# Decoder block on one core: self-attention slots in array quarters, transposes first, split attended products, and GpSimd side tasks behind the low parts

## The diff under test

In stage A a slot's attended products become 64x64 quarters in two halves, over banks 6 and 7, with the scores, in quarters too, between them. The blocks of a slot rotate over banks 2, 6 and 3; the transposes use bank 3. Block 1 (k) of a slot goes to bank 6 and waits for the attended product of the slot before to be converted (`a_oi`). VectorE converts the two score tiles first and the attended product (`a_out`) after them; ScalarE's Sign of the attended product stands behind those of the scores. `project_out` moves behind the v block. The first three slots of stage B follow suit. TensorE's loop over groups in stage A and GpSimd's in stage B are unrolled, and GpSimd waits for `b_olo` before its side tasks in stage B.

```diff
-    t_ps = banks[6]
+    t_ps = banks[3]
-    first_qk_ps, first_v_ps = banks[2], banks[3]
+    a_ps = (banks[2], banks[6], banks[3])
...
# GpSimd, b_slot
                 if merging and s in (4, 5, 6, 7):
+                    wait(pool, b_olo, NP * g + s - LAG)
                     merged_low(s - 4)
                 if not (first and s == 0):
                     b_weights(NP * g + s - 1, (s - 1) % 2)
+                wait(pool, b_olo, NP * g + s - LAG + 1)
-            with pool.Fori(2, G) as g:
+            for g in range(2, G):
...
# TensorE
             def a_block_free(g, m):
-                if m < 2:
-                    wait(pe, ln_lo, 2 * g + 1 + m)
-                else:
-                    wait(pe, a_ri, BLOCKS * g + m - 1)
+                s, kind = m // 3, m % 3
+                n = NP * g + s
+                if kind == 0 and s == 0:
+                    wait(pe, ln_lo, 2 * g + 1)
+                elif kind < 2 or n < LAG:
+                    wait(pe, a_ri, BLOCKS * g + m - 2)
+                if kind == 1:
+                    wait(pe, a_oi, n - LAG)
+                if kind == 2:
+                    wait(pe, a_aT, n - LAG + 1)
...
+            def quarters_of(n, p, step, done):
+                for b in range(2):
+                    for keys in range(2):
+                        side = keys ^ step
+                        for hh in range(2):
+                            h0 = (2 * p + hh) * DH
+                            at = slice(keys * DH, (keys + 1) * DH)
+                            last = pe.matmul(o_pair[hh * DH:(hh + 1) * DH, side, b * P:(b + 1) * P],
+                                             v_sb[at, 2 * side + b, h0:h0 + DH], aT_sb[at, GB * hh + 2 * side + b, :],
+                                             start=step == 0 and b == 0, stop=step == 1, skip_group_check=True)
+                last.then_inc(done, 1)
+
+            def a_attend(n, p, v_count, step):
+                if step == 0:
+                    wait(pe, a_aT, n + 1)
+                    wait(pe, a_fx, v_count)
+                    wait(pe, a_oi, n)
+                else:
+                    wait(pe, a_half, n + 1)
+                quarters_of(n, p, step, (a_half, a_av)[step])
...
+            def score_quarters(s, done):
+                for b in range(GB):
+                    for rows in range(2):
+                        for hh in range(2):
+                            at = b * P + rows * DH
+                            last = pe.matmul(s_ps[hh][rows * DH:(rows + 1) * DH, b * P:(b + 1) * P],
+                                             q_sb[hh * DH:(hh + 1) * DH, s % 2, at:at + DH],
+                                             k_sb[hh * DH:(hh + 1) * DH, s % 2, b * P:(b + 1) * P],
+                                             start=True, stop=True)
+                            if b == GB - 1 and rows == 1:
+                                last.then_inc(done, 1)
...
# TensorE, a_slot
                 if lagged:
+                    if s == 0:
+                        wait(pe, ln_lo, 2 * g + 2)
+                    else:
+                        wait(pe, a_ri, BLOCKS * g + 3 * s)
                     a_transpose(n - LAG, (s - LAG) % 2)
...
-                project(range(GB) if s < NP - 1 else (0, 1, 2))
                 a_rows(g, s)
+                if not (first and s <= LAG):
+                    ...
+                    project_out(n - LAG - 1, p, a_olo, a_pj, (wp_hi, wp_lo), (a_z, 2 * g))
                 if s == NP - 1:
-                    project((3,))
+                    normed_T(g + 1, lambda: wait(pe, a_ri, BLOCKS * (g + 1)))
                 if lagged:
-                    a_attend(n - LAG, p, BLOCKS * gg + 6 * (p // 2) + 6)
-                if s == NP - 1:
-                    normed_T(g + 1, lambda: wait(pe, a_ri, BLOCKS * (g + 1)))
+                    wait(pe, a_ri, BLOCKS * g + 3 * s + 2)
+                    a_attend(n - LAG, p, v_count, 0)
                 a_scores(n, s, BLOCKS * g + 3 * s + 2)
+                if lagged:
+                    a_attend(n - LAG, p, v_count, 1)
...
-            with pe.Fori(1, G) as g:
+            for g in range(1, G):
...
# ScalarE, a_slot
                 if not (first and s <= LAG):
+                    a_out_high(n - LAG - 1)
                     sign_of(g, 3 * s)
...
-                if lagged:
-                    a_out_sign(n - LAG)
-                if lagged:
-                    a_out_high(n - LAG)
                 for i in range(2):
                     ...
                     nc.scalar.activation(s_sgn[:, i, :], s_ps[i][:, :], ACT.Sign).then_inc(a_ssgn, 1)
+                if lagged:
+                    a_out_sign(n - LAG)
...
# VectorE, a_slot
-                if lagged:
-                    a_out(n - LAG)
                 clipped(g, 3 * s + 2, v_rows(s), ri[:, s % 2, :].rearrange("p (a c) -> p a c", a=2), 1.0)
...
-                if lagged:
-                    a_out_low(n - LAG)
                 for i in range(2):
                     wait(dve, a_ssgn, 2 * n + i + 1)
                     V.scalar_tensor_tensor(si[:, i, :], s_sgn[:, i, :], -0.5, s_ps[i][:, :], ALU.mult,
                                            ALU.add).then_inc(a_si, 1)
+                if lagged:
+                    a_out(n - LAG)
                 if not (first and s < LAG):
                     limited(n)
+                if lagged:
+                    a_out_low(n - LAG)
```

More of the change, by code:

```diff
@@ L189, in build @@
     b_pT, b_av, b_ohi, b_olo, b_pj = (sem(n) for n in ("b_pT", "b_av", "b_ohi", "b_olo", "b_pj"))
-    b_half, b_raw = sem("b_half"), sem("b_raw")
+    b_half, b_raw, a_half = sem("b_half"), sem("b_raw"), sem("a_half")
     b_z, b_xb, b_x = sem("b_z"), sem("b_xb"), sem("b_x")
@@ L582, in keep_busy @@
                 for _ in range(count):
-                    pe.matmul(t_ps[:, :], s_sgn[:, 0, 0:P], s_sgn[:, 0, :], start=True, stop=True)
+                    pe.matmul(o_ps[:, :], s_sgn[:, 0, 0:P], s_sgn[:, 0, :], start=True, stop=True)
             keep_busy(20)
@@ L609, in a_block @@
                         wait(pe, ln_lo, 2 * g + 2)
-                    last = split3(proj_ps[m % 2][:, :], [w[:, kt, :] for w in weights],
+                    last = split3(a_ps[m % 3][:, :], [w[:, kt, :] for w in weights],
                                   [t[:, kt, :] for t in (xnT_hi, xnT_lo)], kt == 0, kt == KD - 1)
@@ L619, in a_rows @@
                     for kt in range(KD):
-                        last = split3(proj_ps[m % 2][:, i * QW:(i + 1) * QW],
+                        last = split3(a_ps[2][:, i * QW:(i + 1) * QW],
                                       [t[:, kt, b * P:(b + 1) * P] for t in (xnT_hi, xnT_lo)],
@@ L632, in a_transpose, with a_last_attend @@
                 last.then_inc(a_T, 1)
-            def a_attend(n, p, v_count):
+            def quarters_of(n, p, step, done):
[17 more added lines that the diff above has]
+                quarters_of(n, p, step, (a_half, a_av)[step])
+            def a_last_attend(n, p, v_count):
                 wait(pe, a_aT, n + 1)
@@ L660, in a_scores @@
                 wait(pe, a_si, 2 * n)
[L662 to L669, removed]
+                score_quarters(s, a_S)
             def a_slot(g, s, first=False):
@@ L700, in a_slot @@
                 a_rows(g, s)
+                if not (first and s <= LAG):
+                    p = (s - LAG - 1) % NP
+                    if first:
+                        wait(pe, w_lo, low_count("p", p // 2))
+                    project_out(n - LAG - 1, p, a_olo, a_pj, (wp_hi, wp_lo), (a_z, 2 * g))
                 if s == NP - 1:
-                    project((3,))
+                    normed_T(g + 1, lambda: wait(pe, a_ri, BLOCKS * (g + 1)))
                 if lagged:
@@ L705, in a_slot @@
                     gg = g if s >= LAG else g - 1
-                    a_attend(n - LAG, p, BLOCKS * gg + 6 * (p // 2) + 6)
-                if s == NP - 1:
-                    normed_T(g + 1, lambda: wait(pe, a_ri, BLOCKS * (g + 1)))
+                    v_count = BLOCKS * gg + 6 * (p // 2) + 6
+                    wait(pe, a_ri, BLOCKS * g + 3 * s + 2)
+                    a_attend(n - LAG, p, v_count, 0)
                 if first and s < LAG:
@@ L732, in b_block @@
                 if what == "q":
-                    out_ = first_qk_ps if opens_b(g, s) else q_ps
+                    out_ = a_ps[0] if opens_b(g, s) else q_ps
                     wait(pe, ln_lo, 2 * (G + g) + 2)
                     if opens_b(g, s):
-                        wait(pe, b_k, n)
+                        wait(pe, b_q, n)
                     else:
@@ L744, in b_block @@
                 elif what == "k":
-                    out_ = first_qk_ps if opens_b(g, s) else k_ps
+                    out_ = a_ps[1] if opens_b(g, s) else k_ps
                     if opens_b(g, s):
-                        wait(pe, b_q, n + 1)
+                        wait(pe, a_oi, NP * G + s - LAG)
                     elif n == LAG:
```

(107 more changed lines are left out.)

## The program it belongs to

```python
def make_fxp(x):                      # SCALE = 4096, EPS = 1 / SCALE
    return jnp.trunc(jnp.clip(x, -(8 - EPS), 8 - EPS) * SCALE) / SCALE
# self-attention on layernorm(x): 16 heads of 64
qkv = jnp.einsum('bnd,ed->bne', x, w_qkv)
q, k, v = (make_fxp(tohd(t)) for t in jnp.split(qkv, 3, axis=-1))
dots = make_fxp(jnp.einsum('bhnd,bhmd->bhnm', q, k) * scale)
attn = make_fxp(jax.nn.softmax(dots, axis=-1))
out  = make_fxp(jnp.einsum('bhnm,bhmd->bhnd', attn, v))
out  = make_fxp(jnp.einsum('bne,de->bnd', out_rows, w_proj) + b_proj)
...
x = x + self_attention(layernorm(x))
x = x + cross_attention(layernorm(x), ctx)     # the same 16 heads, no rounding
x = x + ffn(layernorm(x))
```

## Baseline

| what | value |
|---|---|
| time, median of 3 runs | 640.26 us (638.61 to 640.27) |
| profiled execution: time / span | 640.28 / 638.1 us |
| PE busy | 627.1 us (98%) |
| PEld (weight loads) busy | 551.3 us (86%) |
| DVE busy | 513.1 us (80%) |
| ACT busy | 429.5 us (67%) |
| POOL busy | 351.9 us (55%) |
| window 163 to 231 us (stage A): PE / DVE / ACT / POOL busy | 67.97 / 59.61 / 56.40 / 44.37 of 68 us |
| window 320 to 373 us (stage B): PE busy | 53.00 of 53 us |
| granted TensorE clock | 1.00 in all these windows |

### Profiler output for the unedited kernel

The page is one execution under the profiler, slowest core; times in us unless marked ns, Lnnn a source line. Parts: engine busy times, 40 slices in busy tenths (PEclk is TensorE's granted clock), DMA queues, the critical chain, the costliest instruction groups (busy, mean ns, idle before and its releaser), DMA issues.

```text
span 638.1 us, 17839 instructions
## 1 busy us (share of the span) xinstructions
PE 627.1 (98%) x6261; PEld 551.3 (86%) x6261; DVE 513.1 (80%) x976; ACT 429.5 (67%) x1486; POOL 351.9 (55%) x742
## 2 busy tenths in 40 slices
PE   8999999999999999999999998999999999999998
PEld 5788888888888888888998888989998888888987
DVE  6888799988998889877787788776777759788765
ACT  4788788888887888887566775665666644434432
POOL 4898476756676566865697685557465433010000
PEclk9999999999999999999999999999999999999999
DMA  7944000000000000031100000000000000000001
GB/s 224 401 177 191 1 2 2 2 1 0 0 0 0 0 1 0 16 133 67 49 18 2 3 3 17 3 3 3 1 2 3 2 2 2 2 33 25 9 33 34
DMA packets 10018, 23.34 MB, mean 37 GB/s; under 512 B 1618, under 2 KB 6018, under 8 KB 9058
## 3 DMA queue, kind: packets, MB, share of 16 engines
q1 hardware_dynamic: 7794, 14.63, 6.6%
q0 software_dynamic: 1440, 7.08, 3.1%
q10 hardware_dynamic: 720, 0.79, 0.4%
HBM read 20.40 MB, written 2.10 MB: 35 GB/s over the span
## 4 chain that ended last, share of the span: by engine, by line
PE 88%; DVE 5%; POOL 3%; issue 2%; ACT 1%; DMA 0%; SPq 0%; DVEq 0%; POOLq 0%; ACTq 0%
PE bank L576 17%; PE bank L577 16%; PE bank L578 16%; PE pair L641 5%; PE bank L664 5%; PE pair L806 5%; PE bank L788 5%; PE bank L819 4%; PE pair L576 4%; PE pair L577 4%; PE pair L578 4%; PE pair L630 3%; PE bank L594 1%; DVE oT_lo L1464 1%; POOL p_int L361 1%
## 5 line engine op out<-in xcount | busy, mean ns | idle before, releaser
L453 POOL TENSOR_SCALAR p_f<-e_sb,rsum 128x128 f32<-128x128 f32 x256 | 93.5, 385 | 67.7 <-DVE rsum L1530 67.4
L361 POOL TENSOR_SCALAR p_int<-e_sb,rsc 128x128 int16<-128x128 f32 x256 | 106.5, 434 | 6.3 <-issue 5.9
L1140 ACT ACTIVATE e_sb<-bank,neg_max 128x128 f32<-128x128 f32 x256 | 90.8, 379 | 0.2
L1036 ACT ACTIVATE sgn<-bank 128x512 bf16<-128x512 f32 x96 | 54.4, 604 | 34.1 <-PE bank L578 34.1
L1051 ACT ACTIVATE e_sb<-si 128x128 f32<-128x128 int16 x256 | 76.1, 313 | 0.3 <-DVE si L1322 0.2
L1300 DVE SCALAR_TENSOR_TENSOR ri<-sgn,bank 128x512 int16<-128x512 bf16 x96 | 63.3, 683 | 12.0 <-ACT sgn L1036 10.9
L1473 DVE TENSOR_REDUCE neg_max<-bank 128x4 f32<-128x512 f32 x64 | 41.2, 685 | 33.0 <-PE bank L819 32.8
L1189 ACT COPY o_raw<-pair 128x512 f32<-128x512 f32 x29 | 17.0, 585 | 61.2 <-PE pair L806 61.2
L1140 ACT ACTIVATION_READ_ACCUMULATOR e_sb<-bank,neg_max 128x1 f32 x256 | 56.1, 219 | 0.0
L576 PE MATMUL bank<-xnT_hi,wqk_lo 128*128 128x512 f32 x128 | 53.0, 414 | 1.0 <-DVE ri L1300 0.6
L1051 ACT ACTIVATION_READ_ACCUMULATOR e_sb<-si 128x1 f32 x256 | 52.4, 205 | 0.0
(11 more groups left out here) (192 smaller groups left out, 2151.5 us busy)
## 6 DMA issues: line engine op xcount, KB each, us to landing
wB_raw<-in_wB SPq DMA_DIRECT2D x1, 3072.0 KB, 16.4
wB_hi<-in_wB POOLq DMA_DIRECT2D x1, 3072.0 KB, 11.9
wqk_raw<-in_wqk SPq DMA_DIRECT2D x8, 256.0 KB, 7.1
x_sb<-in_x SPq DMA_DIRECT2D x3, 512.0 KB, 14.8
out<-x_sb SPq DMA_DIRECT2D x6, 256.0 KB, 2.3
wqk_hi<-in_wqk POOLq DMA_DIRECT2D x5, 256.0 KB, 9.5
wp_raw<-in_wp SPq DMA_DIRECT2D x1, 1024.0 KB, 10.3
wp_hi<-in_wp POOLq DMA_DIRECT2D x1, 1024.0 KB, 9.0
```

The lines of the kernel that those rows point to most:

```text
L361: i = nc.gpsimd.tensor_scalar(p_int[:, half, t, :], e_sb[:, half, t, :], rsc[:, half, t:t + 1], -0.5, ALU.mult, ALU.add)
L453: i = nc.gpsimd.tensor_scalar(p_f[:, half, t, :], e_sb[:, half, t, :], rsum[:, half, t:t + 1], 0.0, ALU.mult, ALU.add)
L1036: nc.scalar.activation(sgn[:, m % 2, :], proj_ps[m % 2][:, :], ACT.Sign).then_inc(a_sgn, 1)
L1140: last = nc.scalar.activation(e_sb[:, (s - 1) % 2, t, :], s_ps[hh][:, (t % 4) * P:(t % 4 + 1) * P], ACT.Exp, bias=neg_max[:, t:t + 1], sca ...
```

## Expected

The prediction took TensorE to bound stage A, busy 67.97 of 68 us. New waits of 12 us minus a 7 us gain made it 5 us slower; it forecast 644.5 us, range 633.5 to 650.

## Timing with the edit

Run time went up by 1.1%.

The changed kernel takes 647.07 us (646.93 to 647.41) against 640.26 us (638.61 to 641.72): the ratio is 1.0108, 95% interval 1.0083 to 1.0133, so 6.8 us slower, inside the forecast range and 2.6 us above the forecast. The profiled execution took 647.41 us, with a span of 645.2.

The account below looks back on a forecast made before the run.

Parts of the forecast that it names:

- The gain of 0.21 us a slot: Stage A, first attended product to transposes: products and scores in quarters fall from 2.12 to 1.91 us, as in stage B.
- The total of 7 us: Whole gain from quarters: 6 us over 29 slots, near 1 us more in the first three and stage B's opening three.
- the last 1 us: Gain of near 1 us expected in the three first slots and the three that open stage B.
- The wait of 0.4 us in some 31 slots, 12 us: Block 1 waits for the attended product's conversion; TensorE resumes at about 2.3 instead of 1.90 us, all on the path.
- Unrolling and GpSimd's waits should move nothing: Zero effect: TensorE has no idle time at group borders or in stage B to give back or fill.
- The sum: Whole kernel: 12 us of new waits minus 7 us of gain, net 5 us slower.
- The rival: Block 1 starts without visible wait through earlier score release or closer conversions; 7 us stay, 633.5 us; chance of faster 0.27.

## Review

### Why the prediction was right, and where its terms were off

It said that one new wait costs more than the quarters give back. That is the main cause of the slower time: the k block of every slot writes a PSUM bank that holds half of the attended product, and must wait for a conversion that stands third in VectorE's queue. With only the order on ScalarE and VectorE changed, so that this conversion is second, the list of waits has a single one of 0.7 us left for it, instead of 29 with 10.7 us, and the kernel took 631.50 us instead of 647.07. Step by step:

- **The gain of 0.21 us a slot: right.** Products and scores took 1.91 us instead of 2.12. The total of 7 us was too high: with the wait gone, the run up to the last transposes of self-attention weights was 287.2 us instead of 291.4 before, 4.2 us less. The slots that open stage B, part of the last 1 us, gave nothing: from the transposes of self-attention's last slot to those last ones passed 24.6 us instead of 24.0. TensorE's waits show another part of the rest: 0.7 us for the attended product in the first group, 0.8 us for the transposed weights, and 1.8 us, in four waits, instead of 0.3 before the transposes of the normalized rows.
- **The wait of 0.4 us in some 31 slots, 12 us: right in kind, too small.** From the transposes to the k block took 2.42 us; 1.90 was forecast to become 2.3. The wait is 0.52 us and came 29 times. The Sign began 0.24 us before the transposes, not 0.31, and TensorE resumed 0.15 us after the conversion's end. The run in which only the order was changed shows the total: up to the same last transposes, 303.1 - 287.2 = 15.9 us.
- **"Unrolling and GpSimd's waits should move nothing": half wrong, and the step that failed.** Unrolling TensorE's loop alone left 638.09 against 637.97 us. GpSimd's waits, with its loop unrolled, made the kernel before 3.9 us faster (636.35 against 640.27), and the full change without the waits took 653.05 us and not 647.07. The claim that TensorE had no idle time in stage B rested on a window from 320 to 373 us; the whole stage had 3.2 us of waits for VectorE's subtraction `oT_lo`. That subtraction reads two operands in SBUF, takes 0.68 us alone, and took up to 3.3 us beside GpSimd's own tensor_tensors. The waits start GpSimd's work behind it: the longest was then 0.83 us, and the stretch after self-attention 342.2 us instead of 346.7.
- **The sum: three misses that nearly cancel.** Forecast: +12 - 7 + 0 = +5 us. By the spans: +15.9 - 4.2 - 4.6 = +7.1 us (645.2 against 638.1). That the total came so close is in part luck. The forecast of 644.5 us is also 0.8 us less than its own sum gives, 640.26 + 5 = 645.3.
- **The rival, that the k block starts without a visible wait and leaves 633.5 us,** was one change of order away: 631.50 us. But of the 8.7 us of span that this run is shorter than the kernel before, 4.2 come from self-attention and its last slots and 4.5 from GpSimd's waits, not 7 from the quarters.

The sum did not need the source of the 0.21 us, and it is not faster scores. With the scores alone in quarters, behind products on 128*64 parts of the array, products and scores took 2.06 us, 0.06 less, and the kernel 637.71 us against 637.97, no difference. Most of the gain, 0.15 us, comes from having products and scores in one shape of the array.

### What to carry to other kernels

When a PSUM bank is shared between a product and the block behind it, add up the whole queue of the engine that empties it, not the emptying instruction alone: two engines with idle time still gave a wait in every slot, and one exchange of order was worth 15.6 us. Before calling a stage free of idle time, read the waits of the whole stage; three or four long ones hide between full windows. Compare start times too: a wait of 0.1 us in every second slot never showed in the list of waits and took back a whole saving. Order small matmuls so that the array changes shape rarely, and keep a second engine's two-operand work away from a two-operand instruction on the critical path.

### What the runs showed of the hardware

- A change of array shape has a price that the busy time hides. Between matmuls of one shape the next set began after 0.11 us; from 128*64 products to 64*64 scores it began after 0.21 us. Four 64*64 quarters with 128 columns take the 0.11 us that two 128*64 halves take, so products in quarters are no faster by themselves.
- One VectorE tensor_tensor from SBUF was held over four GpSimd tensor_tensors in a row: it began 0.02 us behind the first and took 3.31 us, not 0.68. The Trainium skill, "SBUF — State Buffer", Who interferes with whom, says that VectorE with two SBUF inputs contends with a GpSimd instruction that reads SBUF, and that the issue order decides who blocks. The rows agree, with VectorE second by 0.02 us, and show that it did not get in between GpSimd's instructions.
- The size of that collision differs between runs on different chips: with TensorE's loop unrolled alone, and with the scores alone in quarters, the longest subtraction was 1.93 us and TensorE's waits for it 1.1 us, on a chip where the kernel before took 637.97 us instead of 640.27. Why it differs stays open, and what GpSimd's waits are worth on that chip was not measured.
